# Cross attention: three one-bank score buffers, two banks for the maxima, turned keys loaded in halves, maxima over the whole sequence

**Trace summary.** The page is one execution under the profiler, slowest core; times in us unless marked ns, Lnnn a source line. Parts: engine busy times, 40 slices in busy tenths (PEclk is TensorE's granted clock), DMA queues, the critical chain, the costliest instruction groups (busy, mean ns, idle before and its releaser), DMA issues. The chain is left out here.

```text
span 1324.3 us, 27764 instructions
## 1 busy us (share of the span) xinstructions
PE 1198.2 (90%) x9931; PEld 955.2 (72%) x9931; DVE 873.6 (66%) x2750; ACT 520.6 (39%) x946; POOL 453.7 (34%) x384
## 2 busy tenths in 40 slices
PE   5899999999986899999999999999999727999992
PEld 2566666666664588888888888888888526899992
DVE  6788789778854566777777687777767432444441
ACT  2333333333312254445545545554554312344440
POOL 1344444445354120212233223323321622444441
PEclk9899999999998799999999999999999958999997
DMA  4899940000002778777877877687777269444444
GB/s 133 183 209 208 213 99 1 1 0 1 1 1 71 173 196 206 179 177 188 230 199 193 220 186 185 192 227 209 193 198 176 91 225 377 77 79 77 78 65 119
DMA packets 171529, 193.16 MB, mean 146 GB/s; under 512 B 56569, under 2 KB 158918, under 8 KB 171334
## 3 DMA queue, kind: packets, MB, share of 16 engines
q1 hardware_dynamic: 150886, 169.78, 50.6%
q0 software_dynamic: 12304, 14.10, 6.6%
q10 hardware_dynamic: 8208, 7.53, 2.1%
HBM read 126.94 MB, written 94.37 MB: 167 GB/s over the span
## 5 line engine op out<-in xcount | busy, mean ns | idle before, releaser
L1354 DVE CUSTOM_DVE_ANT_0 scored<-psum_c,bias_row 100x362 f32<-100x362 f32 x512 | 263.4, 534 | 88.9 <-PE psum_c L1011 78.4
L1200 ACT ACTIVATE probs<-psum_c 121x800 f32<-121x800 f32 (+1 forms) x192 | 160.9, 838 | 75.0 <-PE psum_c L1036 74.9
L1011 PE MATMUL psum_c<-keys,queries 96*100 96x362 f32 x512 | 177.0, 375 | 8.1 <-DMA queries<-query_turn 6.7
L1032 PE MATMUL psum_c<-queries,keys 96*121 96x256 f32 (+1 forms) x768 | 160.4, 290 | 0.0
L2023 POOL DMA_INDIRECT acc_scratch<-y,x x57 | 88.2, 1547 | 143.4 <-DMA acc_scratch<-y,x 112.5
L286 PE MATMUL psum_m<-u_t,w_in 128*128 128x400 f32 x320 | 129.2, 536 | 8.0 <-DVE acc L525 7.9
L1036 PE MATMUL psum_c<-shift,shift_w 116*121 116x400 f32 (+1 forms) x384 | 133.2, 347 | 0.8 <-DVE shift L1363 0.8
L1032 PEld LDWEIGHTS psum_c<-queries,keys 96*121 96x121 f32 (+1 forms) x768 | 129.7, 184 | 1.7
L1011 PEld LDWEIGHTS psum_c<-keys,queries 96*100 96x100 f32 x512 | 82.8, 167 | 46.6 <-DVE row_max L1354 28.9
L1273 POOL TENSOR_TENSOR ctx_lo<-ctx_raw,ctx_hi 128x724 fp32r<-128x724 f32 x32 | 55.9, 1747 | 170.1 <-ACT ctx_hi L1164 170.1
L1278 POOL TENSOR_TENSOR rstd_c<-var_eps_c,neg_half_c 100x1 f32<-100x1 f32 x32 | 17.9, 558 | 246.3 <-DVE var_eps_c L1320 246.3
(11 more groups left out here) (222 smaller groups left out, 2703.5 us busy)
## 6 DMA issues: line engine op xcount, KB each, us to landing
keys<-key_turn SPq DMA_DIRECT2D x96, 362.0 KB, 5.7
slot_scratch<-in_empty SPq DMA_DIRECT2D x3, 8643.0 KB, 90.9
w_f<-split_scratch SPq DMA_DIRECT2D x8, 2048.0 KB, 17.5
key_turn<-k_hi SPq DMA_DIRECT2D x32, 362.0 KB, 4.7
key_turn<-k_lo SPq DMA_DIRECT2D x32, 362.0 KB, 5.9
ctx_raw<-in_ctx_t SPq DMA_DIRECT2D x32, 361.0 KB, 6.7
queries<-query_turn SPq DMA_DIRECT2D x192, 50.0 KB, 6.0
ws_raw<-in_w SPq DMA_DIRECT2D x16, 512.0 KB, 7.1
```

The lines of the kernel that those rows point to most:

```text
L1011: pe.matmul(psum[0:L, KV + (h + 1) % 2, 0:CP], queries[p][:, r, j * L:(j + 1) * L], keys[p][:, r, :], start=True, stop=True).then_inc(pe_m ...
L1032: pe.matmul(out[:, QW * j:QW * (j + 1)], keys[p][:, 2 * g + j, cols], queries[p][:, 2 * g + j, :], start=j == 0, stop=False)
L1200: act.activation(probs[pr][0:rows, c, :].rearrange("p (a b) -> p a b", b=2 * L), score_pairs(psum[0:rows, first:first + 2, :].rearrange("p ...
L1354: dve.tensor_tensor_reduce(out=scored[h % 2][:], in0=psum[0:L, KV + (h + 1) % 2, 0:CP], in1=bias_row[:], scale=1.0, scalar=-3e38, op0=ALU. ...
```

**Starting point.**

- time, median of 3 runs: 1327.81 us (1321.5 to 1328.13)
- the profiled execution: 1326.71 us, span 1324.3 us
- TensorE matmul busy: 1198.2 us (90%), 9931 instructions
- TensorE weight load busy: 955.2 us (72%)
- VectorE busy: 873.6 us (66%), 2750 instructions
- ScalarE busy: 520.6 us (39%), 946 instructions
- GpSimd busy: 453.7 us (34%), 384 instructions
- maximum over a bank (VectorE, line 1354): 512 of 534 ns, 263.4 us
- exponent of a pair of banks (ScalarE, line 1200): 192 of 838 ns, 160.9 us

**Reference program.**

```python
def cross(queries, keys, values, mask, Wq, Wk, Wv, Wo):      # queries = layernorm(x); keys = values = ctx_1024
    q = jnp.einsum('bsd,hdk->bhsk', queries, Wq)              # 32 x 16 x 100 x 16
    k = jnp.einsum('bsd,hdk->bhsk', keys, Wk)                 # 32 x 16 x 361 x 16
    v = jnp.einsum('bsd,hdk->bhsk', values, Wv)
    attn = jnp.einsum('bhsk,bhtk->bhst', q, k) / jnp.sqrt(jnp.asarray(DK, q.dtype))
    attn = jnp.where(mask == 0, -jnp.inf, attn)
    p = jax.nn.softmax(attn, axis=-1)
    o = jnp.einsum('bhst,bhtk->bhsk', p, v)
    return jnp.einsum('bsd,ed->bse', o.transpose(0, 2, 1, 3).reshape(...), Wo)
```

**Patch.** The banks of PSUM are dealt out anew: three single banks for scores, each with an exponent of its own (12 a sequence, not 6), one bank for all projections of keys and values, one for the mixed values, two for the maxima alone, and one for small products. The turned maxima move to a corner of the second bank of the maxima. The loads of turned keys and queries are cut in two halves of eight heads, each with its semaphores; the first half waits only for the first six score units of the sequence that used the buffer. The 16 maxima of the next sequence are spread over the whole sequence, the first one at its very start, on TensorE and on VectorE; the order of projections, scores, exponents and mixes changes with it. The computation is the same.

```diff
@@ -792,7 +792,7 @@
         weights = WeightSplit(nc, ctx, constants.t, split)
 
         psum = ctx.enter_context(nc.psum_tensor("psum_c", [P, 8, 512], F32))
-        SCORE, O, KV, MISC = 0, 4, 5, 7
+        SCORE, KV, O, MAX, MISC = 0, 3, 4, 5, 7
 
         x2_out = sem("x2_out")
@@ -809,7 +809,7 @@
         p_zero = sem("p_zero")
         k_out = sem("k_out")
         q_out = sem("q_out")
-        kq_in = [sem(f"kq_in{i}") for i in range(2)]
+        kq_in = [[sem(f"kq_in{half}{i}") for i in range(2)] for half in range(2)]
         pe_k = sem("pe_k")
         act_khi = sem("act_khi")
         v_klo = sem("v_klo")
@@ -831,7 +831,8 @@
         pe_wo = sem("pe_wo")
         v_x2 = sem("v_x2")
 
-        STEPS = 2 * len(ROWS)
+        STEPS = NG * len(ROWS)
+        BANKS = 3
         NC = len(ROWS)
         TURNS = TERMS + 2 * TERMS
         KEY_TERM = (0, 1, 0)
@@ -855,7 +856,7 @@
             return psum[:, MISC, 0:KD * L].rearrange("p (k l) -> p k l", k=KD)
 
 
-        max_t = psum[0:NH, O, NG * L:NG * L + L]
+        max_t = psum[0:NH, MAX + 1, CP:CP + L]
 
         def score_pairs(banks):
 
@@ -875,7 +876,8 @@
             def store_turn(m, p):
                 n = at(m, p)
                 if has(m, p, -2):
-                    sp.wait_ge(kq_in[p], 16 * TURNS * m)
+                    for half in range(2):
+                        sp.wait_ge(kq_in[half][p], 16 * TURNS * m)
                 sp.wait_ge(v_klo, KD * (n + 1))
                 for term, src in enumerate((k_hi, k_lo)):
                     sp.dma_start(key_turn[p, term].rearrange("(k q) c -> q k c", q=P), src[:].bitcast(F32)
@@ -887,19 +889,22 @@
 
             def load_turn(m, p):
                 n = at(m, p)
-                if has(m, p, -2):
-                    sp.wait_ge(pe_score, STEPS * (n - 1))
                 sp.wait_ge(k_out, 32 * (n + 1))
-                for i in range(TERMS):
-                    sp.dma_start(keys[p][PL * i:PL * (i + 1)].bitcast(F32),
-                                 key_turn[p, KEY_TERM[i]].rearrange("(r i) c -> i r c", i=PL)).then_inc(kq_in[p], 16)
                 sp.wait_ge(q_out, 32 * (n + 1))
-                for i in range(TERMS):
-                    for j in range(2):
-                        rows = slice(PL * i + DK * j, PL * i + DK * (j + 1))
-                        sp.dma_start(queries[p][rows, :, j * L:(j + 1) * L].bitcast(F32),
-                                     query_turn[p, QUERY_TERM[i]].rearrange("(r j d) l -> j d r l", j=2, d=DK)[j]
-                                     ).then_inc(kq_in[p], 16)
+                for half in range(2):
+                    if has(m, p, -2):
+                        sp.wait_ge(pe_score, STEPS * (n - 2) + STEPS // 2 * (half + 1))
+                    pairs = slice(PAIRS // 2 * half, PAIRS // 2 * (half + 1))
+                    for i in range(TERMS):
+                        sp.dma_start(keys[p][PL * i:PL * (i + 1), pairs].bitcast(F32),
+                                     key_turn[p, KEY_TERM[i]].rearrange("(r i) c -> i r c", i=PL)[:, pairs]
+                                     ).then_inc(kq_in[half][p], 16)
+                    for i in range(TERMS):
+                        for j in range(2):
+                            rows = slice(PL * i + DK * j, PL * i + DK * (j + 1))
+                            sp.dma_start(queries[p][rows, pairs, j * L:(j + 1) * L].bitcast(F32),
+                                         query_turn[p, QUERY_TERM[i]].rearrange("(r j d) l -> j d r l", j=2, d=DK)[j][:, pairs]
+                                         ).then_inc(kq_in[half][p], 16)
 
             for n in range(2):
                 sp.wait_ge(act_chi, n + 1)
@@ -965,33 +970,33 @@
                                          norm_t[:, d, :], start=d == 0, stop=d == KD - 1)
                 last.then_inc(pe_q, 1)
 
-            def project_k(m, p):
+            def project_k(m, p, ks=range(KD)):
                 n = at(m, p)
                 pe.wait_ge(p_clo, n + 1)
-                if n >= 2:
-                    pe.wait_ge(v_max, NH * (n - 1))
-                if n == 1:
-                    pe.wait_ge(act_v, NC)
-                for k in range(KD):
+                for k in ks:
                     cols = slice(k * P, (k + 1) * P)
+                    if k:
+                        pe.wait_ge(v_klo, KD * n + k)
+                    elif n:
+                        pe.wait_ge(act_v, NC * max(n - 1, 1))
                     for d in range(KD):
-                        last = split_product(psum[:, KV + k, 0:CP], w_hi[:, 0, d, cols], w_lo[:, 0, d, cols],
+                        last = split_product(psum[:, KV, 0:CP], w_hi[:, 0, d, cols], w_lo[:, 0, d, cols],
                                              ctx_hi[p][:, d, :], ctx_lo[p][:, d, :], d == 0, d == KD - 1)
                     last.then_inc(pe_k, 1)
 
             def project_v(m, p, c):
                 n = at(m, p)
-                if c < 2 and n == 0:
-                    pe.wait_ge(v_klo, c + 1)
-                elif c < 2 and has(m, p, 1):
-                    pe.wait_ge(v_klo, KD * (n + 1) + c + 1)
-                elif c < 2:
-                    pe.wait_ge(v_max, NH * n)
+                if c:
+                    pe.wait_ge(act_v, NC * n + c)
+                elif n == 0:
+                    pe.wait_ge(v_klo, KD)
+                elif has(m, p, 1):
+                    pe.wait_ge(v_klo, KD * (n + 2))
                 else:
-                    pe.wait_ge(act_v, NC * n + 1)
+                    pe.wait_ge(act_v, NC * n)
                 start, rows = ROWS[c]
                 for d in range(KD):
-                    last = split_product(psum[0:rows, KV + c % 2, 0:D], ctx_hi[p][:, d, start:start + rows],
+                    last = split_product(psum[0:rows, KV, 0:D], ctx_hi[p][:, d, start:start + rows],
                                          ctx_lo[p][:, d, start:start + rows], w_hi[:, 1, d, :], w_lo[:, 1, d, :],
                                          d == 0, d == KD - 1)
                 last.then_inc(pe_v, 1)
@@ -999,48 +1004,42 @@
             def max_scores(m, p, heads):
                 n = at(m, p)
                 for h in heads:
-                    if h == 0:
-                        pe.wait_ge(kq_in[p], 16 * TURNS * (m + 1))
-                    if h < 2 and n == 0:
-                        pe.wait_ge(v_klo, 2 * KD)
-                    elif h < 2:
-                        pe.wait_ge(act_v, NC * n + 2 + h)
-                    else:
+                    if h % HEADS == 0:
+                        pe.wait_ge(kq_in[h // HEADS][p], 16 * TURNS * (m + 1))
+                    if n and h == 1:
+                        pe.wait_ge(v_shift, n)
+                    elif n or h > 1:
                         pe.wait_ge(v_max, NH * n + h - 1)
                     r, j = h // 2, h % 2
-                    pe.matmul(psum[0:L, KV + (h + 1) % 2, 0:CP], queries[p][:, r, j * L:(j + 1) * L],
+                    pe.matmul(psum[0:L, MAX + h % 2, 0:CP], queries[p][:, r, j * L:(j + 1) * L],
                               keys[p][:, r, :], start=True, stop=True).then_inc(pe_max, 1)
 
             def max_transpose(m, p):
                 n = at(m, p)
                 pe.wait_ge(v_max, NH * (n + 1))
-                if has(m, p, -1):
-                    pe.wait_ge(act_o, n)
                 pe.transpose(max_t, row_max[:], ident[0:L, 0:L]).then_inc(pe_maxt, 1)
 
-            def scores(m, p, i, halves=(0, 1)):
+            def scores(m, p, u):
                 n = at(m, p)
-                pr, c = i // NC, i % NC
+                pr, c, half = u // (2 * NC), u // 2 % NC, u % 2
+                g = 2 * pr + half
                 start, rows = ROWS[c]
-                if 0 in halves and not (type(m) is int and n == 0 and i < 2):
-                    pe.wait_ge(act_exp, STEPS * n + i - 1)
-                for half in halves:
-                    g = 2 * pr + half
-                    out = psum[0:rows, SCORE + 2 * (i % 2) + half, :]
-                    cols = slice(start, start + rows)
-                    for j in range(2):
-                        pe.matmul(out[:, QW * j:QW * (j + 1)], keys[p][:, 2 * g + j, cols],
-                                  queries[p][:, 2 * g + j, :], start=j == 0, stop=False)
-                    if i == 0 and half == 0:
-                        pe.wait_ge(v_shift, n + 1)
-                    last = pe.matmul(score_pairs(out), shift_w[:, g, cols],
-                                     shift[p][:].rearrange("k (j l) -> k j l", j=2), start=False, stop=True)
-                if 1 in halves:
-                    last.then_inc(pe_score, 1)
+                if STEPS * n + u >= BANKS:
+                    pe.wait_ge(act_exp, STEPS * n + u - BANKS + 1)
+                out = psum[0:rows, SCORE + u % BANKS, :]
+                cols = slice(start, start + rows)
+                for j in range(2):
+                    pe.matmul(out[:, QW * j:QW * (j + 1)], keys[p][:, 2 * g + j, cols],
```

(167 more changed lines are left out.)

**Forecast.** TensorE sets the pace at 18.8 us a sequence, but returning keys and queries need 20.5 to 21.0, so 31 x 1.95 = 60 us more, with bank waits vanishing in that shadow: 1388 us, range 1335 to 1450.

**Outcome.** The edit cost 4.2% of the run time.

The changed kernel takes 1380.4 us (median, 1376.37 to 1387.39), the kernel before 1324.65 us in the same comparison: a ratio of 1.0423, 95% interval 1.0394 to 1.0452. It is slower by 55.7 us.

A forecast was written before the change was run, and what follows sets the result against it.

The forecast's parts named there:

- the wait forecast at 60 us: TensorE waiting at the first head of each sequence for returned keys and queries: 31 x 1.95 = 60 us more.
- The gain of two banks and of spread maxima: TensorE's idle at weight loads for the maxima, 1.1 us a sequence, mostly removed: 32 x 1.1 = 35 us at most.
- The loss as a wait of 2 us at the first head in each sequence: Keys and queries return after 20.5 to 21.0 us against 18.8, so TensorE waits 31 x 1.95 us.
- The chain of store and load: Keys and queries, turned and back in SBUF within their own sequence: 20.5 to 21.0 us from its start.
- the nine issues: Issuing the nine loads of turned keys and queries: 4.6 us before, about 3.5 with smaller pieces.
- the store's way back: The low queries' store, issued 5.4 us into the sequence before the change, lands 5.6 us later, 11.0 in all.
- the last load: The last of nine loads lands some 6 us after its issue before, about 4.5 with smaller pieces.
- The pace before: TensorE sets the pace between 700 and 900 us, 18.5 to 18.9 us a sequence; 18.8 was set against the chain.
- The single projection bank: One bank for both key halves puts copy, subtraction and second projection in a row; with VectorE's added work, 1.5 to 2.5 us.
- VectorE's order: VectorE has two maxima more and the statistics ahead of the queries, within the 1.5 to 2.5 us added to the chain.
- The other side: Half pieces land within 18 us, the chain hides behind TensorE, 35 us gained: 1293 us; chance of faster 0.12.

**Why the prediction was right on the time and wrong on the place of the wait.**

The changed kernel took 1380.4 us, 55.7 us more than before; forecast were 1388 us and 60 more, in a range of 1335 to 1450. Sign and size held. The step that named where TensorE would wait did not, so that the size came so close is in good part luck: the wait forecast at 60 us was worth 17, and the rest came mainly from one that the sum did not charge to TensorE.

**The gain of two banks and of spread maxima, put at 1.1 us a sequence: there in the first sequences only.** With the second key half in a bank of its own and the maxima taken from keys that are long in SBUF, four of the first sequences took 17.4 us, against 18.5 in the kernel before. Once the expert routing runs beside the attention, four sequences in a row took 79.5 us together (571.80 to 651.32), and the same four 76.8 in the kernel before. In the longest of them a routing piece of VectorE, which ended at 613.3, held up the first maximum.

**The loss as a wait of 2 us at the first head in each sequence, for keys and queries returning from DRAM: wrong in its place.** In the changed kernel that wait occurs in 8 of 31 sequences, 18 us in all. With maxima that needed no returned keys it took 1363 us, so the return is worth 17 us. The chain of store and load was put at 20.5 to 21.0 us in each sequence, against a pace of 18.8 us. In an undisturbed one (672.63 to 691.40) the low queries' store went out at 7.2 us, which was forecast well (5.4 plus 1.5 to 2.5). But the loads began at 11.2 us, not 13, the nine issues ended at 15.3 us, and the load was down before 18.8 us. In a disturbed one (from 731.86) the same steps came at 9.4, 15.1 and 20.3 us, and the load was down at 22.1. So the store's way back, taken as 5.6 us, took 4.0 in the first and 5.7 in the second; the nine issues, put at 3.5 us, took 4.1 and 5.2; the last load, put at 4.5 us from a median of 6.3, took 1.8 us (issued by 752.18, first matmul at 753.99). The Trainium skill, "DMA: Bandwidth & Descriptors", section "Anatomy of one DMA — SWDGE (gpsimd) path", puts the fixed part of a DMA issued by GpSimd at about 2.0 us; SyncE issued the loads here, and the 1.8 us of the trace for a piece of 25 KB lie close to it, while the queries' stores of 100 KB took 2.7 to 7.7 us, 4.2 in the median. The pace before was put a little low as well: 31 sequences took 589.3 us, 19.0 each, and with 19.0 in place of 18.8 the same sum gives 54 us and not 60.

**The single projection bank, counted only as 1.5 to 2.5 us of that chain: this is the main cause.** TensorE, which runs in program order, does not project the second key half before ScalarE has copied the first and VectorE has subtracted it: the kernel has it wait for that. It stands there for 41 us over the run, 0.4 to 0.7 us in most sequences and 3.0 us in one of four. In the prediction those terms stood in a chain beside TensorE; they stand in TensorE's own queue. With a second bank for the second half, and all else as changed, the time fell from 1380 to 1357 us: 24 of the 56, against 17 for the return. Both cures together gave 40; the other 16 stayed. With the maxima put back behind the value projections as well, one bank took 1387 us and two took 1338 us: 50 us for the bank.

**VectorE's order, named with two maxima and the statistics: the routing piece was missed.** This piece of the expert routing (normalised rows, statistics, positions of earlier sequences), which VectorE does at the end of a sequence, fills 3 us (732.97 to 736.0) once in four sequences, and stands ahead of the first key subtraction. It stood there in the kernel before, too, but its second key half had a bank of its own and did not wait. Moved behind that subtraction, it no longer stopped the second key projection, and the time fell to 1354 us; this and the second bank cure the same wait, so their gains don't add. The Trainium skill, "PSUM — Partial Sum Buffer", section "Engine vs sequencer instructions", says that the queues of ScalarE, VectorE and GpSimd are strictly first in, first out; the trace agrees: the key half was copied by 733.77, and its subtraction began at 736.39, when the routing piece and a maximum were done.

**The clock: not in the prediction.** TensorE had 2.4 GHz through all of 480 to 1040 us; in the changed kernel about 41 us of the attention run at 1.2 GHz, in stretches that each begin at a wait of 2.2 us or more (not behind each such wait: after the 3.0 us at 737 the clock stayed). That is up to 20 us, a good part of the 56. A wait of 3 us that the clock followed so cost more than 3 us.

**The other side, a time of 1293 us when the return hides behind TensorE: the return hid in most sequences, and the time still rose.** Even with return and bank wait both gone, the kernel with spread maxima took 1341 us: TensorE then stood 33 us for row maxima, 24 of them in 13 waits of 1.2 to 3.2 us. With two key banks, spread maxima and real keys took 1357 us and late maxima 1338 us, so the spread lost 19 us there. With one key bank the two orders differ by 7 us the other way (1380 against 1387), and their intervals overlap (1.0394 to 1.0452 and 1.0434 to 1.0517 of the kernel before), so a gain isn't shown.

What stays open: of the last 12 us (1338 against 1325 us, with maxima late and two key banks) the single exponents, the half loads and the order of small transposes each may have a part; no run changed one of them alone.

**What to carry to other kernels.**

A PSUM bank taken from a projection can be paid in the round trip of its readers, in the queue of the engine that stands still for it: look up what that reader has ahead in its own queue, in its longest period, not in the mean one. Spreading one engine's work over a whole period couples two engines all the time; long pieces of the second that a late block of work had absorbed then stop the first. A DMA's median landing time need not be the one that a chain ends with: the median of 6.3 us for pieces of 50 KB became 1.8 us behind the last issue, for pieces of 25 KB. Whether the size or what stood ahead in the queue made the difference is not shown.

**What the runs showed of the hardware.**

In the changed kernel nine of thirteen waits of 2.2 to 3.6 us of TensorE came with the start of a stretch at 1.2 GHz (0.93 mean clock from 900 to 1000 us, 1.00 before); four, of 2.4 to 3.0 us, did not, nor did waits of 0.7 us. With the second key bank and maxima from old keys a wait of 1.5 us (ending at 848.2) was followed by such a stretch too, and another of 1.5 us (at 871.5) by none, so the length of the last wait alone doesn't tell what the clock will do. One exponent over 400 columns took 505 ns and one over 800 took 838 ns, so halving a bank pair costs ScalarE 172 ns a pair; 192 pairs make 33 us, and ScalarE is busy for only 40% of the span.
